# Two-way softmax attention: the column factors applied after the turning, column sums as a tree on GpSimd

**Profile.** How to read it: one execution, slowest core, us unless ns; L and a number is a source line. 1 busy time by engine, 2 the same in 40 slices (tenths; PEclk the granted TensorE clock), 3 DMA queues, 4 the chain that set the end, 5 groups by cost and what they waited for, 6 DMA issues and landing times. The chain is left out here.

```text
span 3794.6 us, 57257 instructions
## 1 busy us (share of the span) xinstructions
PE 3600.3 (95%) x14908; PEld 2094.6 (55%) x14908; DVE 3175.2 (84%) x4915; ACT 3298.3 (87%) x11330; POOL 2890.7 (76%) x2154
## 2 busy tenths in 40 slices
PE   7999999999999999999999999998887999999877
PEld 4555555555555555555555555554445777777556
DVE  5999999999999999999999999996556777776531
ACT  6999999999999999999999999997656777777521
POOL 4888888888888888888888888886553888888600
PEclk8999999999999999999999999999987999999868
DMA  1000000000000000000001000000001111112326
GB/s 46 1 1 1 12 1 1 12 1 1 1 12 1 1 12 1 1 12 1 1 1 29 1 1 1 1 1 1 1 1 45 57 58 57 58 57 59 109 73 245
DMA packets 73675, 92.27 MB, mean 24 GB/s; under 512 B 9867, under 2 KB 37586, under 8 KB 73362
## 3 DMA queue, kind: packets, MB, share of 16 engines
q1 hardware_dynamic: 72050, 87.40, 7.6%
q10 hardware_dynamic: 1312, 1.31, 0.1%
HBM read 79.78 MB, written 4.72 MB: 22 GB/s over the span
## 5 line engine op out<-in xcount | busy, mean ns | idle before, releaser
L409 ACT ACTIVATE a_s<-a_ps_s,a_minus_top 128x64 f32<-128x64 f32 x4096 | 1284.0, 648 | 5.3 <-DVE a_minus_top L495 5.3
L461 POOL TENSOR_TENSOR a_s<-a_s,a_row_inv 128x1024 f32<-128x1024 f32 x512 | 974.0, 1902 | 396.1 <-DVE a_row_inv L530 394.9
L466 POOL TENSOR_TENSOR a_s<-a_s,a_col_inv 128x1024 f32<-128x1024 f32 x512 | 1211.7, 2367 | 0.0
L409 ACT ACTIVATION_READ_ACCUMULATOR a_s<-a_ps_s,a_minus_top 128x1 f32 x3072 | 1026.1, 550 | 0.0
L295 PE MATMUL a_ps_s<-a_x_k,a_q_t 128*128 128x512 f32 x2048 | 993.1, 608 | 33.8 <-ACT a_s L409 8.1
L512 DVE TENSOR_REDUCE a_col_sum<-a_s 128x64 f32<-128x1024 f32 x512 | 994.5, 1942 | 0.0
L306 PE MATMUL a_ps_u<-a_a_t,x_tok 128*128 128x512 f32 x2048 | 964.1, 593 | 2.8 <-ACT a_u_t L386 2.8
L379 ACT ACTIVATE a_a_t<-a_ps_t 128x512 f32<-128x512 f32 x1024 | 719.2, 909 | 21.2 <-PE a_ps_t L36 21.1
L421 ACT ACTIVATE a_s<-a_s 128x1024 f32<-128x1024 f32 x512 | 698.8, 1365 | 0.4 <-POOL a_s L461 0.4
L306 PEld LDWEIGHTS a_ps_u<-a_a_t,x_tok 128*128 128x128 f32 x2048 | 387.3, 190 | 480.5 <-issue 476.5
L36 PEld LDWEIGHTS a_ps_t<-ident,a_s 128*128 128x128 f32 x4096 | 475.6, 141 | 319.8 <-issue 261.2
(11 more groups left out here) (240 smaller groups left out, 4570.2 us busy)
## 6 DMA issues: line engine op xcount, KB each, us to landing
m_reach<-sums SPq DMA_DIRECT2D x128, 256.0 KB, 3.1
ring_w<-in_L_ffn_weight SPq DMA_DIRECT2D x128, 256.0 KB, 7.9
x_in<-in_x SPq DMA_DIRECT2D x8, 512.0 KB, 4.6
x_tok<-in_x SPq DMA_DIRECT2D x16, 256.0 KB, 5.8
m_c_t<-m_bc_t SPq DMA_DIRECT2D x32, 128.0 KB, 2.3
out<-e_out SPq DMA_DIRECT2D x16, 256.0 KB, 2.3
y<-e_y_quad ACTq DMA_DIRECT2D x64, 4.0 KB
s_w_qkv<-in_L_conv_wk ACTq DMA_DIRECT2D x1, 512.0 KB, 5.0
```

Source lines behind the costliest of these rows:

```text
L409: last = nc.scalar.activation(s[:, t % RING, g * L:(g + 1) * L], ps_s[:, t % 2, g * L:(g + 1) * L], ACT.Exp, bias=minus_top[:, t % 2, g:g ...
L461: pool.tensor_tensor(view, view, row_inv[:, t % 2, :, None].to_broadcast([P, F, L]), ALU.mult).then_inc(scaled1, 1)
L466: pool.tensor_tensor(view, view, col_inv[:, t % 2, None, :].to_broadcast([P, F, L]), ALU.mult).then_inc(scaled2, 1)
```

**Starting point.**

- time, median of 3 (lowest, highest): 3801.84 us (3800.41, 3804.68)
- profiled execution: time, span: 3796.32 us, 3794.6 us
- mean granted TensorE clock: 0.969
- busy in the span: TensorE, VectorE, ScalarE, GpSimd: 3600.3, 3175.2, 3298.3, 2890.7 us
- 128x512 copy of turned tiles, ScalarE (L379): 1024 times, 719.2 us busy
- multiply with column factors, GpSimd (L466): 512 times, 1211.7 us busy
- column sum, VectorE (L512): 512 times, 994.5 us busy

**Task.**

```python
q, k, v = proj(wq, bq), proj(wk, bk), proj(wv, bv)
scores = jnp.einsum('bhlfc,bhmgc->bhlfmg', q, k) / jnp.sqrt(jnp.float32(c))
a = jax.nn.softmax(scores, axis=4)      # over m: 64 positions ("rows" in the kernel)
a = jax.nn.softmax(a, axis=5)           # over g: 16 features ("columns")
z = jnp.einsum('bhlfmg,bhmgc->bhlfc', a, v)
z = jnp.transpose(z, (0, 2, 3, 4, 1)).reshape(b_, l, f, c * h)
attn_out = z @ wo.T + bo
```

**Modification.** The tile itself is no longer multiplied with the 64 column factors before it is turned. GpSimd adds the tile's halves, then the halves of that, and VectorE adds the remaining four groups and inverts. GpSimd writes the 64 factors twice side by side (`col_two`, 128x128), TensorE turns that (`flip`) through the `ps_t` ring, ScalarE copies it once (`c_t`: the factor of key m stands on its partition, for all 128 queries), and VectorE, in place of ScalarE's copy, multiplies each turned half with it on the way from PSUM to `a_t`. `ps_t` buffers of turned halves are now released by VectorE (`scaled2`), the others by ScalarE (`emptied`), and `nth` counts each kind. ScalarE's eight single-group exponentials are split in two fours around the copies. VectorE sums nine groups instead of ten, ScalarE accumulates seven. Weighing, joining and ending come one round later.

```diff
     NEAR = F // 2
-    DVE_SUMS = 10
+    DVE_SUMS = 9
     UNIT = 4
...
     PER_B = 2 * H * UNIT
-    END = N + 16
+    END = N + 17
     with ExitStack() as ctx:
...
         row_sum, row_inv = sb("a_row_sum", [P, 2, F]), sb("a_row_inv", [P, 2, F])
-        col_sum, col_inv = sb("a_col_sum", [P, 2, L]), sb("a_col_inv", [P, 2, L])
+        half_sum, part_sum = sb("a_half_sum", [P, T // 2]), sb("a_part_sum", [P, 2, T // 4])
+        col_sum, col_inv, col_two, c_t = sb("a_col_sum", [P, 2, L]), sb("a_col_inv", [P, 2, L]), sb("a_col_two", [P, 2, 2, L]), sb("a_c_t", [P, 2, P])
         ps_s, ps_t = ps("a_ps_s", [P, 2, T]), ps("a_ps_t", [P, 2, 512])
...
         row_summed, row_inverted, scaled1, exp2 = sem("row_summed"), sem("row_inverted"), sem("scaled1"), sem("exp2")
-        col_summed, col_inverted, scaled2 = sem("col_summed"), sem("col_inverted"), sem("scaled2")
+        halved, quartered, col_summed = sem("halved"), sem("quartered"), sem("col_summed")
+        col_inverted, col_doubled, scaled2 = sem("col_inverted"), sem("col_doubled"), sem("scaled2")
         weighted, u_copied, joined, z_copied, based, added = sem("weighted"), sem("u_copied"), sem("joined"), sem("z_copied"), sem("based"), sem("added")
...
-            b, at = n // PER_B + 1, n % PER_B - 30
-            return b if b < B and 0 <= at < 5 else None, at
+            slots = (28, 29, 32, 33, 36)
+            b, at = n // PER_B + 1, n % PER_B
+            return (b, slots.index(at)) if b < B and at in slots else (None, None)
...
-            return (n - 14) // UNIT if n % UNIT == 2 and 14 <= n and (n - 14) // UNIT < UNITS else None
+            return (n - 15) // UNIT if n % UNIT == 3 and 15 <= n and (n - 15) // UNIT < UNITS else None
...
-            u = (n - 16) // UNIT
-            return u if n % UNIT == 0 and n >= 16 and u % H == H - 1 and u < UNITS else None
+            u = (n - 17) // UNIT
+            return u if n % UNIT == 1 and n >= 17 and u % H == H - 1 and u < UNITS else None
...
             for n in range(END + 1):
+                if 0 <= n - 5 < N:
+                    add("flip", n - 5)
+                if ends(n) is not None:
+                    add("end", ends(n))
                 b, at = prepared(n)
...
                     add("ask", asked(n))
-                if ends(n) is not None:
-                    add("end", ends(n))
                 if 0 <= n - 6 < N:
...
         fill = order_of_fills()
+        by_act, by_dve = [w for w in fill if w[0] != "turn"], [w for w in fill if w[0] == "turn"]
+        nth = {w: i + 1 for part in (by_act, by_dve) for i, w in enumerate(part)}
+        kinds = list(fill)
...
             def place(i):
-                if i >= 2:
-                    pe.wait_ge(emptied, i - 1)
+                if i >= 2 and kinds[i - 2][0] == "turn":
+                    pe.wait_ge(scaled2, nth[kinds[i - 2]])
+                elif i >= 2:
+                    pe.wait_ge(emptied, nth[kinds[i - 2]])
                 return ps_t[:, i % 2, :]
...
                 else:
-                    pe.wait_ge(emptied, fill["prepare", b, 1] + 1)
+                    pe.wait_ge(emptied, nth["prepare", b, 1])
                     for i in range(TILES):
...
                 out = place(fill["ask", u])
-                pe.wait_ge(emptied, fill["prepare", b, 3] + 1)
+                pe.wait_ge(emptied, nth["prepare", b, 3])
                 nc.tensor.matmul(out, k["w_score"][:, h, :], x_q[:, b % 2, 512 * part:512 * part + 512], start=True, stop=True).then_inc(filled, 1)
...
                 if j == 0:
-                    pe.wait_ge(emptied, fill["ask", u] + 1)
+                    pe.wait_ge(emptied, nth["ask", u])
                 if t >= 2:
...
                 if j == 0:
-                    pe.wait_ge(emptied, fill["turn", UNIT * u + UNIT - 1, 1] + 1)
+                    pe.wait_ge(scaled2, nth["turn", UNIT * u + UNIT - 1, 1])
                     if u >= 1:
...
+            def flip(t):
+                out = place(fill["flip", t])
+                pe.wait_ge(col_doubled, t + 1)
+                transpose(nc, out[:, 0:P], col_two[:, t % 2].rearrange("p two m -> p (two m)"), k["ident"][:]).then_inc(filled, 1)
+
             def turn(t):
-                pe.wait_ge(scaled2, t + 1)
+                pe.wait_ge(exp2, t + 1)
                 for half in range(2):
...
                     score(n)
+                if 0 <= n - 5 < N:
+                    flip(n - 5)
+                if ends(n) is not None:
+                    end(ends(n))
                 b, at = prepared(n)
...
                     ask(asked(n))
-                if 10 <= n and (n - 10) // UNIT < UNITS:
-                    weigh((n - 10) // UNIT, (n - 10) % UNIT)
+                if 11 <= n and (n - 11) // UNIT < UNITS:
+                    weigh((n - 11) // UNIT, (n - 11) % UNIT)
                 if joins(n) is not None:
                     join(joins(n))
-                if ends(n) is not None:
-                    end(ends(n))
                 if 0 <= n - 6 < N:
...
-            def turn_copy(t):
-                u, j = t // UNIT, t % UNIT
-                for half in range(2):
-                    i = fill["turn", t, half]
-                    act.wait_ge(filled, i + 1)
-                    if j == 0 and half == 0 and u >= 2:
-                        act.wait_ge(weighted, u - 1)
-                    nc.scalar.activation(a_t[:, u % 2, 4 * half:4 * half + 4, j * P:(j + 1) * P], ps_t[:, i % 2, :].rearrange("p (i q) -> p i q", q=P),
-                                         ACT.Copy).then_inc(emptied, 1)
+            def flip_copy(t):
+                i = fill["flip", t]
+                act.wait_ge(filled, i + 1)
+                if t >= 2:
+                    act.wait_ge(scaled2, 2 * (t - 1))
+                nc.scalar.activation(c_t[:, t % 2, :], ps_t[:, i % 2, 0:P], ACT.Copy).then_inc(emptied, 1)
...
-            def far(t):
+            def far(t, groups):
                 act.wait_ge(maxed, t + 1)
...
                     act.wait_ge(filled, fill["turn", t - RING, 1] + 1)
-                for g in range(NEAR, F):
+                for g in groups:
                     total = {} if g < DVE_SUMS else {"accum_out": row_sum[:, t % 2, g:g + 1]}
...
                                                 bias=minus_top[:, t % 2, g:g + 1], **total)
-                last.then_inc(exp_far, 1)
+                if groups[-1] == F - 1:
+                    last.then_inc(exp_far, 1)
...
             for n in range(END + 1):
-                if 0 <= n - 7 < N:
-                    turn_copy(n - 7)
                 if joins(n) is not None:
...
                 if 0 <= n - 1 < N:
-                    far(n - 1)
+                    far(n - 1, range(NEAR, NEAR + 4))
+                if 0 <= n - 5 < N:
+                    flip_copy(n - 5)
+                if ends(n) is not None:
+                    end_copy(ends(n))
                 b, at = prepared(n)
...
                     ask_copy(asked(n))
-                if ends(n) is not None:
-                    end_copy(ends(n))
+                if 0 <= n - 1 < N:
+                    far(n - 1, range(NEAR + 4, F))
                 if 0 <= n - 1 < N:
...
             def offset_rows(b):
-                pool.wait_ge(emptied, fill["prepare", b, 4] + 1)
+                pool.wait_ge(emptied, nth["prepare", b, 4])
                 pool.tensor_tensor(q_bk[:, b % 2], q_bk0[:], k["b_score"][:, 2, None, :].to_broadcast([P, TILES, H]), ALU.add).then_inc(q_bk_made, 1)
...
-            def columns(t):
+            def double(t):
                 pool.wait_ge(col_inverted, t + 1)
-                view = s[:, t % RING].rearrange("p (g m) -> p g m", g=F)
-                pool.tensor_tensor(view, view, col_inv[:, t % 2, None, :].to_broadcast([P, F, L]), ALU.mult).then_inc(scaled2, 1)
+                if t >= 2:
+                    pool.wait_ge(filled, fill["flip", t - 2] + 1)
+                pool.tensor_copy(col_two[:, t % 2], col_inv[:, t % 2, None, :].to_broadcast([P, 2, L])).then_inc(col_doubled, 1)
+
+            def tree(t):
+                pool.wait_ge(exp2, t + 1)
+                if t >= 1:
+                    pool.wait_ge(quartered, t)
+                pool.tensor_tensor(half_sum[:], s[:, t % RING, 0:T // 2], s[:, t % RING, T // 2:T], ALU.add).then_inc(halved, 1)
+                pool.wait_ge(halved, t + 1)
+                if t >= 2:
+                    pool.wait_ge(col_summed, t - 1)
+                pool.tensor_tensor(part_sum[:, t % 2], half_sum[:, 0:T // 4], half_sum[:, T // 4:T // 2], ALU.add).then_inc(quartered, 1)
...
                 b, part, h = unit(u)
-                pool.wait_ge(emptied, fill["end", u] + 1)
+                pool.wait_ge(emptied, nth["end", u])
                 pool.wait_ge(based, b + 1)
...
             for n in range(END + 2):
+                if 0 <= n - 4 < N:
+                    tree(n - 4)
                 if 0 <= n - 2 < N:
                     rows(n - 2)
-                if 0 <= n - 5 < N:
```

(32 more changed lines are left out.)

**Predicted.** The prediction took ScalarE to bound the attention before at 5.00 us a round and TensorE after at 4.88 us: 3802 - 61 us over 512 rounds + 5 us of lag = 3746 us, range 3722 to 3835 us.

**Effect.** Change in run time: -1.7%.

The time fell from 3801.12 us (median of 4 runs beside it) to 3736.51 us (3734.15 to 3739.98, 4 runs): ratio 0.9829, interval [0.9812, 0.9846], 64.6 us less. The forecast was 3746 us. The clock has no part in it: the mean granted TensorE clock is 0.969 before and 0.968 after, and 1.00 in both in the window of 1500 to 2000 us.

A forecast was written before the change was run, and what follows sets the result against it.

The forecast's parts named there:

- ScalarE sets the round before: Attention before the change: ScalarE, busy 496.75 of 500 us, sets the 5.0 us round, with TensorE and VectorE close behind.
- VectorE stays under TensorE: Attention after the change: VectorE's round goes from 4.83 to 4.7 us, below TensorE's 4.88 us.
- the two multiplies: VectorE's new multiplies out of PSUM, taken at the shift's 0.66 us each, adding 1.32 us a round.
- ScalarE was put at 4.3 us: ScalarE's round in the attention after the change, without the copies of turned tiles: about 4.3 us.
- the 1.4 us of busy time named for the copies: Both ScalarE copies of turned tiles, which the change removes: 56.1 us over 40 rounds, 1.4 us each at most.
- the 0.4 us of new work: ScalarE's added work: one 128x128 copy and one more accumulator read, some 0.4 us by estimate.
- GpSimd was put near 4.3 us: GpSimd's round in the attention after swapping its multiply for smaller work: stays near 4.3 us.
- The 2.07 us: GpSimd's new work on 512, 256 and 128 elements, sized at 2.07 us, replacing a 2.37 us multiply.
- TensorE sets the round after, at 4.88 us: Attention after the change: TensorE bounds the round, 4.30 + 0.45 + 0.13 = 4.88 us, saving 61 us over 512 rounds.
- asking and joining: TensorE's share of these matmuls, four of 0.47 us in four rounds, entered as 0.45 us a round.
- The extra round of lag: End of the attention: one more round of lag gives back 5 us of the gain.
- waiting between TensorE and VectorE might turn it slower: New buffer ring through VectorE makes each wait for the other: 5.08 us a round, 3845 us; slower by over 0.2%: chance 0.22.

**Why the prediction was right, point by point.**

The main cause: before, ScalarE set the pace of the attention, and the change took its two 128x512 copies out of PSUM off it. With ScalarE relieved alone in the old kernel (its six accumulated sums left out, 0.55 us a round from start to start, where the change saves it some 0.7 us) the time fell by 87 us, to 3712.53 us; with VectorE relieved alone, by 1.3 us a round of its column sum, it stayed at 3798.64 us. The change moved the limit to TensorE, which has one transpose more in every round, and gave part of the gain back there.

- That ScalarE sets the round before was read from its 496.75 busy us of 500, with TensorE at 491.01 and VectorE at 482.90. Right, and shown by the two runs just named. The shares alone were a thin reason: 98% for TensorE hid 5% of room. With both ScalarE and VectorE relieved, the same TensorE work went in rounds of 4.80 instead of 5.04 us, and its busy time rose only from 491.01 to 499.25 us. Its weight loads rose from 257.69 to 269.03 us, by 4.4%. The Trainium skill, Perfetto Trace Analysis, section "Identifying the Most-Contended Engine", holds that the share of matmul busy time is not a good measure of how close TensorE is to its roofline, and names the share of weight loads as one to use instead. The trace agrees as to the change, with 4.4% against the 5.1% by which the rounds of the whole attention came faster, while matmul busy time rose by 1.7%; as to the level, 269.03 of 500 us of weight loads is what a full TensorE shows here, so 54% and not 100% is the mark.
- That VectorE stays under TensorE was summed to 4.7 us a round. It runs back to back in 4.76 us (two successive multiplies start at 1519.05 and 1523.81 us), 0.06 us more. From start to start, the two multiplies take 1.19 us where 1.32 us was put, 0.13 us less. Against that, the shift takes 0.66 us where it took 0.57 us, and the row sum with its inverse 0.95 us where it took 0.85 us and where the sum had it no longer than before; the parts missed in both directions and nearly cancelled. VectorE could still have held the round; with one group's sum moved from it to ScalarE the time is 3735.49 us against 3736.51 us, so it doesn't.
- ScalarE was put at 4.3 us, though 5.0 less the 1.4 us of busy time named for the copies plus the 0.4 us of new work gives 4.0 us. Each of those two sizes is too large: in the old kernel the two copies take 0.97 us from start to start (1501.86 to 1502.83 us), and the new copy and read take 0.17 and 0.09 us. It is busy 454.50 us in the window of 500 us, 101.6 rounds of 4.92 us, so 4.47 us; it doesn't matter, since it is no limit any more. GpSimd was put near 4.3 us, and that too doesn't follow from its own terms: 4.26 less 2.37 plus 2.07 us is 3.96 us. The 2.07 us went by size alone; the two additions and the doubling take 1.28, 0.73 and 0.29 us, 2.30 us together. It is at 424.32 / 101.6 = 4.18 us, no limit either.
- That TensorE sets the round after, at 4.88 us, was summed from 4.30 us, 0.45 us for a share of asking and joining, and 0.13 us for the new transpose. Right: it is busy 499.73 of 500 us, and with the new transpose made twice the time rose by 43 us. The round is 4.92 us, and the batch work, left out of the sum on both sides, is in the measured 5.04 and 4.92 us alike. The difference of 0.12 us a round, 61 us, is the one forecast. That it fits to the hundredth is partly luck: from start to start the transpose takes 0.11 us and the asking and joining matmuls 0.43 us each, once a round on the mean (four of the 0.47 us that was named would have been 0.47 us, not 0.45 us), so two terms were 0.02 us too large, and the waits of some 0.02 us a round were put at nothing.
- The extra round of lag was put at 5 us. From the last score to the last sum it is 40.7 us instead of 39.3 us, so 1.4 us: with the tiles running out, a round has little in it. This term was too large by 3.6 us; the rest of the 9.5 us between 3746 and 3736.5 us is within the scatter between runs (the two profiled spans are 56.3 us apart, the medians 64.6 us).
- That waiting between TensorE and VectorE might turn it slower, at 5.08 us a round (3848 us by the working of the forecast, where 3845 us was put), didn't come: the waits of TensorE for VectorE's multiply are 7.2 us in 200 us at the flip, and most of that is no loss, since the new transpose and those waits together cost 66 us (3736.51 against 3670.36 us with the old TensorE work and nothing else in the way), of which 0.107 x 512 = 55 us is the transpose itself. That leaves about 11 us for waits, which agrees with the 12 us that the doubled transpose didn't add. Two separate differences of medians stand behind this, each uncertain by a few us.
- The new schedule of the small work was given no value, and put alone on the old kernel it has none: 3803.22 us.

**What to carry to other kernels.**

When four engines are all above 85%, relieve one at a time and leave work out if need be: here 1.3 us a round off VectorE's costliest sum was worth nothing, and 0.55 us a round off ScalarE 87 us. The price of moving work is paid on whichever engine is next, so sum that engine's round from start to start of its instructions, with what the change adds to it, before counting the gain. One 128x128 transpose of 0.11 us a round took back 55 us by its length (doubling it cost 43 us, and having it at all, with its waits, 66 us), almost as much as the change brought in all.

**What the runs showed that I had not expected.**

The length of a ScalarE instruction in the profile changes without its rate, and it is long where the engine is behind. The same copy out of PSUM shows 909 ns on the mean in the kernel before and 590 ns with the accumulated sums left out, though two of them take 0.97 us from start to start in both (1501.86 to 1502.83 us, and 1503.74 to 1504.71 us); the accumulator reads went from 550 to 236 ns with the change. The group of 1500 to 1700 us, with the sums left out:

```profile
L379 ACT ACTIVATE a_a_t<-a_ps_t 128x512 f32<-128x512 f32 x84 | 45.2, 590 | 3.1 <-PE a_ps_t L36 2.7
```

Within the kernel before, the lengths grow from the last idle time on. After a wait of 1.63 us a read takes 0.23 us, and one round later 0.30 us:

```profile
1501.86 1.08 ACT L379 ACTIVATE a_a_t<-a_ps_t 128x512 f32<-128x512 f32 x2 [1.63 <-PE a_ps_t L36]
...
1504.36 0.23 ACT L409 ACTIVATION_READ_ACCUMULATOR a_s<-a_ps_s,a_minus_top 128x1 f32 x1
...
1509.00 0.30 ACT L409 ACTIVATION_READ_ACCUMULATOR a_s<-a_ps_s,a_minus_top 128x1 f32 x1
```

The Trainium skill, Perfetto Trace Analysis, section "DVE / Act Engine Instruction (TENSOR_ADD, Activation, etc)", has the profiled window end with the acknowledgement of the writes, later than the point at which the next instruction may begin to fetch; the trace agrees in so far as 909 ns long copies start 0.48 us apart. Why the overlap grows with the time since the last wait, no run here shows. In this kernel costs on ScalarE are to be taken from start to start.

VectorE's shift, the same instruction on the same operands, went from 655 to 741 ns, and the next one follows 0.66 us instead of 0.57 us later. The change put it between other instructions: the row inverse before it and the column sum behind it became the column sum and the column inverse. That alone doesn't settle it, for in the old kernel with only the accumulated sums left out, where VectorE has its old order, it is 700 ns on the mean of all 512, and with only the column sum cut to a quarter 653 ns. The runs don't tell the reason.
